# A two-layer transformer on 8 cores: order of transfers, who issues them, and filler matmuls in the load stage

**Profile.** One profiled execution on the slowest core, in us unless ns is written; L12 is line 12 of the kernel. 1 busy time (PEld: TensorE's weight loads), 2 busy tenths in 40 slices (PEclk: granted clock), 3 DMA queues, 4 the chain that ended last, 5 costly groups with the idle time before them and its releaser, 6 DMA issues.

```text
span 873.2 us, 22442 instructions; the slowest of 8 cores (861.4 to 873.2 us)
## 1 busy us (share of the span) xinstructions
PE 764.3 (88%) x8810; PEld 542.5 (62%) x8810; DVE 622.5 (71%) x994; ACT 573.0 (66%) x1265; POOL 514.1 (59%) x978
## 2 busy tenths in 40 slices
PE   6889999999989999665889898899999999988875
PEld 3575333333313789654777777777777777877665
DVE  1758889898831647376678898888898887885235
ACT  1203888888866343364778888888888887877332
POOL 8022444444451134268777888988888887874122
PEclk9988999999978999897789999999999999999698
DMA  7520011110000000041102122112222112103000
GB/s 211 130 85 17 24 36 36 37 36 10 9 8 6 2 1 1 16 129 55 36 22 57 56 64 62 28 37 63 63 62 58 20 49 63 44 9 98 7 2 13
DMA packets 42609, 38.48 MB, mean 44 GB/s; under 512 B 9668, under 2 KB 36804, under 8 KB 42504
## 3 DMA queue, kind: packets, MB, share of 16 engines
q1 hardware_dynamic: 42504, 37.05, 16.1%
HBM read 33.30 MB, written 2.36 MB: 41 GB/s over the span
## 4 chain that ended last, share of the span: by engine, by line
DVE 19%; PE 11%; ACT 10%; issue 8%; POOL 3%; POOLq 0%; DVEq 0%; ACTq 0%
DVE d_acc_kv L1913 6%; DVE d_dec L1922 3%; DVE d_acc_q L1913 3%; ACT d_tt L1844 2%; ACT d_ad L1801 2%; PE ps L1686 2%; ACT d_acc_kv L1754 2%; PE ps L1554 2%; DVE d_r_sb L1977 2%; DVE d_ktok L1943 1%; ACT d_raw_k L1753 1%; POOL d_inv L1509 1%; POOL d_term L1502 1%; PE ps L1673 1%; PE ps L1694 1%
## 5 line engine op out<-in xcount | busy, mean ns | idle before, releaser
L610 ACT ACTIVATE a_prob<-ps 128x512 f32<-128x512 f32 (+2 forms) x320 | 155.7, 558 | 77.7 <-PE ps L575 75.3
L635 DVE TENSOR_REDUCE a_mx<-ps 128x2 f32<-128x1024 f32 (+3 forms) x160 | 169.3, 1113 | 31.6 <-PE ps L557 27.3
L1554 PE MATMUL ps<-x1p,d_w_parts 128*128 128x512 f32 (+2 forms) x576 | 152.3, 390 | 12.6 <-ACT d_acc_kv L1754 9.1
L1509 POOL TENSOR_TENSOR d_inv<-d_inv,d_term 128x24 f32<-128x24 f32 (+5 forms) x224 | 137.0, 611 | 17.6
L1554 PEld LDWEIGHTS ps<-x1p,d_w_parts 128*128 128x128 f32 x576 | 95.0, 197 | 27.9 <-ACT d_acc_kv L1754 14.0
L512 POOL TENSOR_SCALAR_AFFINE_SELECT a_prob<-a_prob 128x128 f32<-128x128 f32 (+1 forms) x192 | 59.7, 326 | 81.1 <-ACT a_prob L610 78.7
L1502 POOL TENSOR_TENSOR d_term<-d_lane,d_inv 128x24 f32<-128x24 f32 (+5 forms) x224 | 82.6, 369 | 15.4
L589 PE MATMUL ps<-a_prob,a_v 128*32 128x512 f32 (+3 forms) x768 | 85.7, 528 | 4.3 <-POOL a_prob L512 4.3
L1913 DVE SCALAR_TENSOR_TENSOR d_acc_kv<-d_raw_k,d_par,d_acc_kv 128x1023 f32<-128x1023 f32 (+2 forms) x48 | 62.9, 1311 | 33.5 <-ACT d_acc_kv L1754 32.9
L575 PE MATMUL ps<-q,k 51*128 51x512 bf16 (+2 forms) x320 | 82.1, 383 | 2.0 <-ACT a_prob L610 1.3
L551 PE MATMUL ps<-k,q 48*128 48x512 bf16 (+3 forms) x384 | 67.5, 335 | 3.8 <-DVE a_mx L635 1.8
(11 more groups left out here) (253 smaller groups left out, 1739.1 us busy)
## 6 DMA issues: line engine op xcount, KB each, us to landing
d_wr<-in_dw SPq DMA_DIRECT2D x16, 512.0 KB, 4.2
d_abc<-scratch_alpha SPq DMA_DIRECT2D x16, 512.0 KB, 4.2
d_gb<-scratch_g SPq DMA_DIRECT2D x16, 128.0 KB, 4.2
d_wo<-in_wo SPq DMA_DIRECT2D x16, 128.0 KB
scratch_q<-p_parts SPq DMA_DIRECT2D x12, 128.0 KB, 2.4
q<-scratch_q SPq DMA_DIRECT2D x16, 96.0 KB
q<-a_nparts SPq DMA_DIRECT2D x96, 2.0 KB
x_tok<-in_x SPq DMA_DIRECT2D x2, 512.0 KB
```

The costliest lines, as they stand in the source:

```text
L610: inc(nc.scalar.activation(prob[:, y % PB, g:g + heads, off:], ps[:, PLACE["st", n, x], 0:heads * w].rearrange("p (h c) -> p h c", c=w), A ...
L635: inc(nc.vector.tensor_reduce(out, ps[:, bank:bank + 2, 0:heads * w].rearrange("p r (h c) -> p r h c", c=w), AX.X, ALU.max, negate=True), ...
L1509: inc(nc.gpsimd.tensor_tensor(rest, rest, term[:, 0:known, :, i + 1:], ALU.subtract), "solved")
L1554: last = nc.tensor.matmul(out, wp[g][:, k, i, :], xp[:, part, k, tokens], start=(k == 0 and j == 0), stop=(k == KE - 1 and j == 2))
```

**Timings so far.**

| what | us |
|---|---|
| time, median of 3 runs | 880.18 (877.98 to 890.31) |
| the profiled execution's own time | 874.91 |
| its slowest core's span (core 6) | 873.2 |
| the other cores' spans | 861.4 to 869.9 |
| busy on core 6: PE / DVE / ACT / POOL | 764.3 / 622.5 / 573.0 / 514.1 |
| load stage, then attention, on core 6 | 0 to 46.1, from 46.1 on |

**Reference program.**

```python
x = layernorm(x + attention(x))      # causal, 32 query heads, 8 key/value heads, rotary tables; x is [2, 1024, 256]
x = layernorm(x + gated_ffn(x))      # int8 weights, inner width 1024
x = layernorm(x + gated_delta(x))    # 16 heads, short convolutions, a recurrence over time
x = layernorm(x + sign_ffn(x))       # weights reduced to their signs
```

**Modification.**

- TensorE runs 9 bf16 matmuls of 512 columns on a tile of ones before the first transpose; the tile is the first that GpSimd sets.
- Q's weights are fetched right after K's, ahead of the rotary tables, on a semaphore of their own.
- The stores of jobs 1 and 2 are issued by ScalarE from its own program; SyncE keeps job 0's, and those of jobs 3 and 4 move behind the barrier.
- Unit 0's q is fetched in two halves: tokens 0 to 511 before the barrier (after job 1 is stored), tokens 512 to 1023 behind it, on a second semaphore. TensorE waits for that one at the seventh score tile of unit 0 only.
- The weights of the FFN, of the output projection and of the first delta head are no longer fetched in the load stage: the output projection's follow the last stores, the others come in the attention after unit 2's and unit 3's rows; unit 2's q and k are fetched after unit 0's rows, and not before them.
- The 8 filler matmuls ahead of the first scores go away.

```diff
@@ fetch_unit
+            if what in (0, 1):
+                src = dram["q"][0:count * D, what, kv * G + 2 * r:kv * G + 2 * r + 2, :]
+                sp.dma_start(cst["q"][p][s, what, 2 * r:2 * r + 2, :], src).then_inc(arrived, 16)
@@ load_and_project
+        WARM_UP, BRIDGE = 9, 16
+        def store_k(sp):
+            sp.wait_ge(low, 1)
+            for r in range(2):
+                sp.dma_start(dram["k"][:, :, r * HALF:(r + 1) * HALF].rearrange("s p t -> p s t"),
+                             parts[r * KR:(r + 1) * KR, 0]).then_inc(stored[0], 16)
+        def store_q(eng, m):
+            _, c, n = jobs[m]
+            eng.wait_ge(low, m + 1)
+            for s in range(3):
+                dst = dram["q"][s * D:(s + 1) * D, n, c * HQ // 2:(c + 1) * HQ // 2, :].rearrange("d h t -> h d t")
+                eng.dma_start(dst, parts[:, m % DEPTH, s, :]).then_inc(stored[m % DEPTH], 16)
+        def rest_of_transfers(sp):
+            sp.wait_ge(stored[2 % DEPTH], stores(2))
+            fetch_unit(sp, cst, dram, 0, cst["second_in"], 1)
+            for m in range(FIRST_JOBS, len(jobs)):
+                store_q(sp, m)
@@ sync
             sp.dma_start(wk[:], w["wk"]...).then_inc(k_in, 16)
+            sp.dma_start(wq[:], w["wq"]...).then_inc(wq_in, 16)
...
-            sp.dma_start(wq[:], w["wq"]...).then_inc(q_in, 16)
...
-            for one in later:
-                one.fetch(sp)
-            for m in range(FIRST_JOBS):
-                store(sp, m)
+            store_k(sp)
             sp.wait_ge(v_clear, 2 + 2 * len(cst["k"]))
-            for what, of in (("k", (0,)), ("q", range(1, FIRST_JOBS))):
-                for m in of:
-                    sp.wait_ge(stored[m % DEPTH], stores(m))
-                fetch_unit(sp, cst, dram, 0, cst["first_in"], what)
-            store(sp, FIRST_JOBS)
+            sp.wait_ge(stored[0], stores(0))
+            fetch_unit(sp, cst, dram, 0, cst["first_in"], "k")
+            sp.wait_ge(stored[1], stores(1))
+            fetch_unit(sp, cst, dram, 0, cst["first_in"], 0)
@@ tensor
+            pe.wait_ge(v_clear, 1)
+            for _ in range(WARM_UP):
+                nc.tensor.matmul(ps[:, 7, :], cst["k"][0][:, 0:P], cst["k"][0][:, 0:HALF], start=True, stop=True)
             pe.wait_ge(ident_in, 16)
@@ scalar
                 nc.scalar.activation(parts[:, m % DEPTH, 0], rot[:, m % RING], ACT.Copy).then_inc(high, 1)
+                if 1 <= m - 1 < FIRST_JOBS:
+                    store_q(act, m - 1)
@@ attention, rows and sync
+            if h == 1 and n == 0:
+                load(2)
+            if h == 1 and n in (2, 3):
+                (w, hw)[n - 2].fetch(sp)
...
-        cst["store_last"](sp)
+        cst["rest_of_transfers"](sp)
         for stored, count in cst["all_stored"]:
             sp.wait_ge(stored, count)
+        ow.fetch(sp)
         load(1)
-        E_.walk("SP", {"qk": lambda n: load(n + 2), "rows": rows, "move": move})
+        E_.walk("SP", {"qk": lambda n: load(n + 2) if n else None, "rows": rows, "move": move})
@@ attention, scores
-            if n == 0:
-                keep_busy(nc, ps, ident, O, 8 if x == 0 else 3)
+            if n == 0 and x:
+                keep_busy(nc, ps, ident, O, 3)
             if x == 0:
                 pe.wait_ge(qk_in[p], QK_IN * (n // NB + 1))
+            if n == 0 and x == FIRST_HALF[0]:
+                pe.wait_ge(cst["second_in"], QK_IN // 2)
```

More of the change, by code:

```diff
@@ L96, in fetch_unit @@
             s = slice(r * ROWS + first * D, r * ROWS + (first + count) * D)
-            if what == "q":
+            if what in (0, 1):
+                src = dram["q"][0:count * D, what, kv * G + 2 * r:kv * G + 2 * r + 2, :]
+                sp.dma_start(cst["q"][p][s, what, 2 * r:2 * r + 2, :], src).then_inc(arrived, 16)
+            elif what == "q":
                 src = dram["q"][0:count * D, :, kv * G + 2 * r:kv * G + 2 * r + 2, :].rearrange("p n h t -> p n (h t)")
@@ L102, in fetch_unit, with load_and_project @@
                 sp.dma_start(cst["k"][p][s, :], bass.AP(src.tensor, src.offset, [[0, count], [T, D], [1, T]])).then_inc(arrived, 16)
-def load_and_project(nc, ps, x_tok, xT, cst, dram, w, later):
+def load_and_project(nc, ps, x_tok, xT, cst, dram, w):
     with phase(nc) as ctx:
@@ L130, in load_and_project @@
         ident_in, k_in, tables_in, q_in, v_in = sem("p_ident_in"), sem("p_k_in"), sem("p_tables_in"), sem("p_q_in"), sem("p_v_in")
+        wq_in = sem("p_wq_in")
         transposed = sem("p_transposed")
@@ L146, in load_and_project @@
         stores = lambda m: 16 * sum(pieces(o) for o in range(m % DEPTH, m + 1, DEPTH))
+        def store_k(sp):
[14 more added lines that the diff above has]
+                store_q(sp, m)
+        cst["rest_of_transfers"] = rest_of_transfers
+        cst["all_stored"] = [(stored[m % DEPTH], stores(m)) for m in range(len(jobs) - DEPTH, len(jobs))]
         block = ctx.enter_context(nc.Block())
@@ L154, in _ @@
             sp.dma_start(wk[:], w["wk"].rearrange("(k p) s n -> p k s n", p=P)).then_inc(k_in, 16)
+            sp.dma_start(wq[:], w["wq"].rearrange("(k p) s n -> p k s n", p=P)).then_inc(wq_in, 16)
             for r in range(2):
@@ L160, in _ @@
             sp.dma_start(sin[:], w["sin"]).then_inc(q_in, 16)
-            sp.dma_start(wq[:], w["wq"].rearrange("(k p) s n -> p k s n", p=P)).then_inc(q_in, 16)
             sp.dma_start(bq[:], w["bq"]).then_inc(q_in, 16)
@@ L168, in _ @@
             sp.dma_start(masks[:], w["masks"]).then_inc(masks_in, 16)
-            for one in later:
-                one.fetch(sp)
[L171 to L182, removed]
-            for m in range(FIRST_JOBS):
-                store(sp, m)
-            sp.wait_ge(v_clear, 2 + 2 * len(cst["k"]))
-            for what, of in (("k", (0,)), ("q", range(1, FIRST_JOBS))):
-                for m in of:
-                    sp.wait_ge(stored[m % DEPTH], stores(m))
-                fetch_unit(sp, cst, dram, 0, cst["first_in"], what)
-            store(sp, FIRST_JOBS)
-            cst["store_last"] = lambda sp: store(sp, len(jobs) - 1)
-            cst["all_stored"] = [(stored[m % DEPTH], stores(m)) for m in range(len(jobs) - DEPTH, len(jobs))]
+            store_k(sp)
+            sp.wait_ge(v_clear, 2 + 2 * len(cst["k"]))
+            sp.wait_ge(stored[0], stores(0))
+            fetch_unit(sp, cst, dram, 0, cst["first_in"], "k")
+            sp.wait_ge(stored[1], stores(1))
+            fetch_unit(sp, cst, dram, 0, cst["first_in"], 0)
         @block.tensor
         def _(pe):
+            pe.wait_ge(v_clear, 1)
+            for _ in range(WARM_UP):
+                nc.tensor.matmul(ps[:, 7, :], cst["k"][0][:, 0:P], cst["k"][0][:, 0:HALF], start=True, stop=True)
             pe.wait_ge(ident_in, 16)
@@ L214, in _ @@
                 if m == 1:
-                    pe.wait_ge(q_in, 64)
+                    pe.wait_ge(wq_in, 16)
                 if m >= 2:
@@ L234, in _ @@
                 last.then_inc(v_ready, 1)
-            keep_busy(nc, ps, ident, 0, 16)
+            keep_busy(nc, ps, ident, 0, BRIDGE)
         @block.gpsimd
         def _(pool):
+            nc.gpsimd.memset(cst["k"][0][:], 1.0).then_inc(v_clear, 1)
             nc.gpsimd.memset(cst["pow_half"][:], -0.5).then_inc(made, 1)
             nc.gpsimd.memset(v_aug[:], 0.0).then_inc(v_clear, 1)
-            pool.wait_ge(v_clear, 1)
+            pool.wait_ge(v_clear, 2)
             nc.gpsimd.memset(v_aug[:, :, :, D:D + 1], 1.0).then_inc(v_clear, 1)
             for p in range(len(cst["q"])):
-                nc.gpsimd.memset(cst["k"][p][:], 1.0).then_inc(v_clear, 1)
+                if p >= 1:
+                    nc.gpsimd.memset(cst["k"][p][:], 1.0).then_inc(v_clear, 1)
                 nc.gpsimd.memset(cst["q"][p][:], 0.0).then_inc(v_clear, 1)
@@ L296, in _ @@
                 if m == 1:
-                    dve.wait_ge(q_in, 64)
+                    dve.wait_ge(q_in, 48)
                 dve.wait_ge(projected, m + 1)
@@ L315, in _ @@
             nc.vector.tensor_scalar(cst["hidden"][:], masks[:, 0:P], BIG, None, ALU.mult).then_inc(made, 1)
-            dve.wait_ge(v_clear, 2)
+            dve.wait_ge(v_clear, 3)
             dve.wait_ge(v_in, 48)
@@ L381, in weight_banks, with attention @@
     return out
-def attention(nc, ctx, ps, x_tok, yT, cst, dram, ow, w, ahead):
+def attention(nc, ctx, ps, x_tok, yT, cst, dram, ow, w, hw, ahead):
     sb = lambda n, s, d=F32: ctx.enter_context(nc.sbuf_tensor(f"a_{n}", s, d))
@@ L2182, in build @@
         cst["first_in"] = ctx.enter_context(nc.semaphore("a_qk_in0"))
+        cst["second_in"] = ctx.enter_context(nc.semaphore("a_q_in0"))
         delta, first_ffn = ExitStack(), ExitStack()
@@ L2207, in build @@
                          {"wq": a["wq2"], "wk": a["wk2"], "wv": a["wv"], "bq": a["bq2"], "bk": a["bk2"], "bv": a["bv"],
-                          "cos": a["c_cos"], "sin": a["c_sin"], **{n: a["c_" + n] for n in ("ident", "valid", "above", "upto", "below", "masks")}},
```

(4 more changed lines are left out.)

**Outcome.** Faster: a run takes 0.5% less time than it did.

The changed kernel took 871.79 us in the median of 20 runs (868.93 to 881.66), the kernel before, beside it on the same chips, 875.87 us (871.53 to 890.31): a ratio of 0.995, 95% interval 0.9927 to 0.9974. That is 4.4 us, and less than half of the 10.5 us that were forecast.

A forecast was written before the change was run, and what follows sets the result against it. The prediction took SyncE's queue to bound the load stage, with arithmetic bounding it after the change. The first maximum 12 us earlier, less 1 to 3, gave about 10.5 us: 869.5 us, range 863 to 876.

The forecast's parts named there:

- the load stage ended with SyncE's queue: Load stage: SyncE's stores and fetches of k and q close it at about 46 us; after the change arithmetic does.
- the 8 fillers ahead of the first scores: TensorE before unit 0's first maximum: fillers take 3.75 us, some of it a real wait for nothing; their removal helps.
- the second half of q and the first rows would cost little: Start of attention: q's second half costs 0 to 2 us of wait, unit 1's first rows 1 us.
- the warm-up would save some 3 us in K's projection: K's projection in the load stage: about half of its 6 us goes, and everything behind K moves up.
- the pace of the last matmuls: K's projection: matmuls take 593 ns at the end against a 1061 ns median, the basis for the warm-up's gain.
- the load stage's end at 37 us: Load stage: ends at about 37 us rather than 46, 9 us earlier, bound by arithmetic.
- the start 12 us earlier: Start of attention: with the fillers gone too, unit 0's first maximum comes near 38 us, 12 us earlier.
- GpSimd was to end at about 36 us: Load stage: GpSimd's last arithmetic, on v, ends at about 36 us instead of 39.1.
- "up to 2 us" for some ten more issues of SyncE in the attention: Attention: SyncE carries some ten more issues, a loss of up to 2 us.
- Its losses: Attention: 0 to 2 us for q's second half, 1 for unit 1's rows, up to 2 for SyncE's added issues.
- The way to the other side that the forecast named: Attention: SyncE's later issues hold up rows and units by more than the start gave, ending at about 884 us; slower by over 2%: 0.02.

**Why the direction was right and the size was not.**

The forecast was 10.5 us less, in the range 863 to 876 us; the kernel took 871.79 us against 875.87, which is 4.4 us less by the ratio of 0.995 (0.9927 to 0.9974). That the forecast time of 869.5 us came within 2.3 us of it is in good part luck: it was counted down from 880.18 us, the median of 3 runs, and over 20 runs the kernel before took 4.3 us less than that, which hides most of the 6.1 us by which the gain was too large.

The main cause of this small gain is a large one that is mostly spent again: attention starts 9.5 us earlier (first maximum at 41.0 instead of 50.5 us, mean over the cores), and 5.8 us of that are lost in SyncE's in-order queue, where unit 2's fetch and the weights of the FFN and of the delta head now stand in front of transfers that the pipeline waits for. With unit 2's fetch given to ScalarE 4.1 of the 5.8 us came back. With these deferrals alone, on the kernel before, the kernel was slower by 5.4 us (ratio 1.0062, 1.0036 to 1.0088), and with all of the change but them it took 0.9909 of the time before. The 5.4 us are not what they cost beside the early start: there, unit 7 was closed only 2.3 us earlier without them, as unit 2's fetch at its old place then held up unit 0's rows (unit 1 followed after 27.8 us instead of 23.7).

- Right: that the load stage ended with SyncE's queue and, in the changed kernel, would end with arithmetic. With the stores of Q taken over by ScalarE and half of q left for later, TensorE was back at 40.5 us and not at 46.1 (means over the cores), about 1 us behind GpSimd's last work on v on each core. It was right too that the 8 fillers ahead of the first scores were of no use: the first score came at once, which is the other 3.9 of the 9.5 us. The early start needs neither the deferrals (first maximum at 40.6 us without them) nor the warm-up (41.3 us without it).
- Right: that the second half of q and the first rows would cost little. Unit 0 took 25.1 us in both kernels, and unit 1 followed after 23.9 us where it was 23.7.
- Wrong: that the warm-up would save some 3 us in K's projection, and with it 3 us of all that follows. K's first rotation starts at 18.1 us, before at 17.9. The warm-up ends at 5.8 us, and on the slowest core TensorE then stood idle 2.51 us for x and 1.34 us more after the first transposes. Behind the burst the first transposes ran faster there (273 ns at best, where the shortest was 417 to 421 before), but the granted clock then showed 0.50 from 10 to 16 us, the 1.2 GHz level, and K's matmuls had 708 ns in the median and 1116 at most; on two of the eight cores even the first transposes took 421 ns. Taking the pace of the last matmuls as what a warm-up would give to all of them was the error. That pace can be had without one: on core 0 of the kernel before, and on two cores of the changed kernel without the warm-up, K's matmuls took 592 or 593 ns in the median and 643 or 644 at most, 3.65 us in all instead of 6.09 on core 1. On these three cores the 16 transposes ahead ran in one stretch; whether that is what decides, no run shows. That activity releases a throttled clock is what the Trainium skill says too ("TensorE: Matmul & The Clock Gate", Part 1); the 273 ns behind the burst and the 0.50 behind the waits agree with it.
- Wrong: the load stage's end at 37 us, which came at 40.5, and with it the start 12 us earlier, which was 9.5. GpSimd was to end at about 36 us; in the mean it ended at 39.6, later than the 38.9 of before. Beside the 3 us of the warm-up, ScalarE paid for its new issues: the first three took 3.74 us on the slowest core, its next split waited 3.94 us, and VectorE 1.83 us for that. The last addition of v came at 37.0 us in the mean, 0.7 us later than before.
- Wrong, and the term that decides: "up to 2 us" for some ten more issues of SyncE in the attention. They cost 5.8 us. The forecast's own rows have six issues at 3.81 to 4.36 us, so ten are some 7 us of the queue, and it had no row to show the gaps that would take them. Its losses also add up to 1 to 5 us, where its sum took off 1 to 3. The 6 + 6 issues of a unit take 8.2 to 8.5 us of SyncE, the 12 of a unit's rows at least 8 and the 5 of its output 3.2, so that 19 of each 24.1 us are spoken for; what is added to this queue moves the rows behind it. In the kernel before, unit 2's fetch lay from 58.5 to 66.7 us, most of it while SyncE would have had to wait for unit 0's maxima anyway. Moved behind unit 0's rows, it made unit 1's rows go out at 92.78 us on the slowest core, although their last part was cut at 82.1, and unit 2 followed unit 1 after 27.1 us in the mean instead of 24.1. With this one fetch given to ScalarE, which is idle then, that distance was 24.1 us again on every core (ratio 0.9928).
- The rest of the 5.8 us is the weights. Seven of their eight issues stood before the moves of the output (132.0 us on the slowest core), for which ScalarE's next copy and then TensorE waited. With them issued by ScalarE as well, the units from the second on were 24.1 us apart, but unit 1 came 3.3 us late, as unit 0's rows or unit 1's q met the weights' traffic (TensorE waited 4.42 us on one core); the ratio was 0.9909 and not the 0.988 that was expected.
- The clock did not start the loss, but it has a part in it. TensorE's granted clock is lowered to 0.50 between 68 and 76 us also where unit 2's fetch is on ScalarE, and there the next unit keeps its 24.1 us. In the changed kernel it falls a second time behind the wait for unit 1's rows (0.72 to 0.88 in 94 to 100 us, on six of eight cores), and on these cores the loss is some 1.2 us more than the wait (4.0 against 2.75 us on the slowest).

The way to the other side that the forecast named, rows and units held up by SyncE's later issues, was the right mechanism. It took 5.8 us of the 9.5 that the start gave, and so it did not turn the sum.

**What to carry to other kernels.**

Before a transfer is moved back in an in-order queue, look at what the queue does at its old place: time there may be free, because it waits for results, while at the new place every issue (0.6 to 0.7 us each here) pushes back what the pipeline waits for. Look again when the stage itself starts earlier: here the results then came sooner, and the free time at the old place was gone (unit 1 followed unit 0 after 27.8 us instead of 23.7). Count the queue's issue time against the period of the steady stage (19 of 24.1 us here), and ask of every issue that is added which transfer then comes later. An early start counts only as far as it is still there at the end of the stage, which the distance from unit to unit shows at once.

**What the runs showed of the hardware.**

- Three issues of ScalarE's queue, for 128 KB each, took 3.74 us beside SyncE's own six (3.99 us), and the next three 1.80 us. On ScalarE such an issue is time taken from arithmetic: its next split waited 3.94 us.
- The granted clock in the profile's stretches reads 1.00 over the first 18 us of the kernel before (core 6), in which transposes take 421 ns, as against 273 ns just behind the warm-up, and K's matmuls 1061 ns in the median, as against 592 at best. So the column isn't to be trusted ahead of its first change; the durations are. The Trainium skill ("TensorE: Matmul & The Clock Gate", section "Seeing it yourself") warns that such trace events have been seen to be unreliable; this trace agrees.
- The start of attention differs by up to 2.9 us between the cores of one execution of one kernel (48.9 to 51.8 us before), along with the arrival of x: on these two cores the last transpose of x starts at 9.7 and at 11.7 us. Single cores should not be compared for effects of that size.
